# Base parts placed freely in a layer's sum, two element passes moved to ScalarE, and a new order of work

## What was changed

- On ScalarE rather than VectorE: the evacuation of a's sum (`evacuate_a`) and the normalisation of x (`normalise_x`). The evacuation of y stays on ScalarE and now also waits for e's silu of the tile before.
- On TensorE the base part of a layer may stand anywhere in its sum of eight basis parts: a's stands after basis 2 and not 6, d's after 3 and not 6, z's after 2 and not 6, e's after 1. For e the base part is a step of its own, and the adding of the d branch, which waits for a transfer, stands after basis 5 with its own semaphore `d_added`, on which the reload of yd0 and the transposing of d's output now wait.
- The step lists of all four engines are in a new order; their rounds start at another step, and the first period is -1 and not -2. x is loaded and normalised for the next tile at another place.

No matmul, product or transfer is added or removed. In the diff, lines removed from the step lists are cut (the lists are shown above).

```diff
@@ -559,6 +559,7 @@
     rstd_ready = each("rstd_ready", "pazde")
     spread = each("spread", "pazde")
     moved = each("moved", "azde")
+    d_added = sem("d_added")
     u_ready = each("u_ready", "pazde")
     y_summed = sem("y_summed")
     y_ready = sem("y_ready")
@@ -613,8 +614,8 @@
     def periods(eng, body):
-        first, last = 4, NT - 2
-        for t in range(-2, first):
+        first, last = 4, NT - 1
+        for t in range(-1, first):
             body(t, False)
         with eng.Fori(first, last) as t:
             body(t, True)
@@ -725,7 +726,7 @@
         def load_yd0(t):
             gate(y_stored, 128 * (t + 1))
-            gate(based["e"], t - 1)
+            gate(d_added, t - 1)
             for s in range(2):
                 sp.dma_start(view(yd0, s * W, [[2 * W, 2], [1, W]]),
                              dram(ysc, s * HALF, [[W, P], [8 * ROW, 2], [1, W]])).then_inc(yd0_loaded, 16)
@@ -779,23 +780,23 @@
                     sp.dma_start(dst, fo[p0:p0 + 16, :].rearrange("p (a w) -> p a w", a=4)).then_inc(o_stored, 16)
         def body(t, fresh):
+            if live(t + 1):
+                load_x(t + 1)
             if live(t):
                 store_y(t)
+                load_yd0(t)
             if live(t - 1):
                 store_a(t - 1)
             if live(t):
-                load_yd0(t)
                 load_ya(t)
-            if live(t - 2):
-                load_fo(t - 2)
             if live(t - 1):
                 store_d(t - 1)
+            if live(t - 2):
+                store_result(t - 2)
+            if live(t - 1):
                 load_ad_d(t - 1)
                 load_ad_a(t - 1)
-            if live(t + 2):
-                load_x(t + 2)
-            if live(t - 2):
-                store_result(t - 2)
+                load_fo(t - 1)
         periods(sp, body)
         sp.wait_ge(o_stored, 128 * NT)
@@ -846,11 +847,16 @@
             act.wait_ge(centred[name], t + 1)
             A(u[name][:, :], flat(), ACT.Copy).then_inc(moved[name], 1)
+        def normalise_x(t):
+            act.wait_ge(x_loaded, 80 * (t + 1))
+            A(xt[:, :], xt[:, :], ACT.Identity, bias=gs[:, 1:2], scale=gs[:, 0:1]).then_inc(xn_ready, 1)
         def evacuate_y(t):
             act.wait_ge(y_summed, t + 1)
             if not known(t) or t >= 1:
                 act.wait_ge(centred["e"], t)
                 act.wait_ge(y_stored, 128 * t)
+                act.wait_ge(s_ready["e"], t)
             A(y[:, :], flat(), ACT.Identity, bias=part("bp")).then_inc(y_ready, 1)
         def evacuate_a(t):
@@ -883,63 +889,67 @@
         def body(t, fresh):
             if fresh:
...
+                before[0] = ("a", t - 1)
+            if live(t - 2):
+                power("e", t - 2, 0)
+            if live(t - 1):
+                root("a", t - 1)
+            if live(t - 2):
+                square("e", t - 2, 1)
+            if live(t - 1):
+                deviation("d", t - 1)
+            if live(t - 2):
+                power("e", t - 2, 1)
+            if live(t - 1):
+                square("a", t - 1, 0)
+                root("d", t - 1)
+                ratios("a", t - 1)
+                power("a", t - 1, 0)
+                move("e", t - 1)
+                square("a", t - 1, 1)
+                power("a", t - 1, 1)
+            silus(t - 1)
+            if live(t - 1):
+                square("d", t - 1, 0)
             if live(t):
                 evacuate_y(t)
             if live(t - 1):
+                ratios("d", t - 1)
+                power("d", t - 1, 0)
+            if live(t - 2):
+                move("z", t - 2)
+                deviation("z", t - 2)
+            if live(t - 1):
                 square("d", t - 1, 1)
             if live(t - 2):
                 root("z", t - 2)
             if live(t - 1):
+                evacuate_a(t - 1)
                 deviation("e", t - 1)
                 power("d", t - 1, 1)
                 root("e", t - 1)
+            if live(t + 1):
+                normalise_x(t + 1)
             if live(t - 2):
                 square("z", t - 2, 0)
                 ratios("z", t - 2)
                 power("z", t - 2, 0)
+            if live(t + 1):
+                deviation("p", t + 1)
+            if live(t - 2):
                 square("z", t - 2, 1)
             if live(t + 1):
...
+                root("p", t + 1)
             if live(t - 2):
                 power("z", t - 2, 1)
...
+            if live(t):
+                move("a", t)
             if live(t - 1):
                 square("e", t - 1, 0)
+                ratios("e", t - 1)
             if live(t):
                 move("d", t)
...
                 deviation("a", t)
...
         act.wait_ge(w_ready, 1)
         act.preload_act_table_set("natural_log_exp_and_others")
@@ -1083,7 +1093,7 @@
         def transpose_out(t):
             dve.wait_ge(basis_used, used("d", t))
-            wait(dve, based["e"], t)
+            wait(dve, d_added, t)
             dve.wait_ge(yd_ready, 2 * (min(t + 2, NT) if known(t) else t + 2))
             for q in range(4):
                 nc.vector.transpose(view(do, 1024 * (q // 2) + 256 * (q % 2), [[16, 16], [512, 2], [1, 16]]), acc[:, q, :]).then_inc(do_ready, 1)
@@ -1107,59 +1117,54 @@
         def body(t, fresh):
             if live(t - 1):
...
                 product("d", t - 1, 0)
                 product("d", t - 1, 1)
...
                 product("d", t - 1, 2)
             if live(t - 2):
                 apply("z", t - 2)
+            if live(t):
+                transpose_yd(t)
             if live(t - 1):
                 product("d", t - 1, 3)
+                apply("e", t - 1)
                 product("d", t - 1, 4)
...
                 product("d", t - 1, 5)
...
             if live(t - 2):
                 product("z", t - 2, 0)
...
             if live(t - 1):
                 transpose_out(t - 1)
             if live(t - 2):
                 product("z", t - 2, 1)
+                residual_weights(t - 2)
                 product("z", t - 2, 2)
                 product("z", t - 2, 3)
                 product("z", t - 2, 4)
...
                 product("z", t - 2, 5)
             if live(t - 1):
                 product("e", t - 1, 0)
+            if live(t - 2):
+                evacuate_out(t - 2)
+            if live(t):
+                apply("a", t)
+            if live(t - 1):
                 product("e", t - 1, 1)
...
                 product("e", t - 1, 2)
                 product("e", t - 1, 3)
                 product("e", t - 1, 4)
                 product("e", t - 1, 5)
             if live(t):
+                apply("d", t)
                 product("a", t, 0)
+            if live(t - 1):
+                evacuate_z(t - 1)
+            if live(t + 1):
+                apply("p", t + 1)
+            if live(t):
+                product("a", t, 1)
+                product("a", t, 2)
+                product("a", t, 3)
+                product("a", t, 4)
+                product("a", t, 5)
         setup()
         periods(dve, body)
@@ -1287,61 +1292,39 @@
             shift_rows(fb_w)
             base("z", t).then_inc(based["z"], 1)
+        def base_e(t):
+            base("e", t).then_inc(based["e"], 1)
         def others_e(t):
...
             gate(ad_d_loaded, 128 * (t + 1))
...
+            tiles(acc, eye, ad_d, start=False, stop=False).then_inc(d_added, 1)
         def body(t, fresh):
             if fresh:
...
+                last[0] = (logged["z"], t - 1)
+            if live(t - 1):
                 basis("a", t - 1, 7)
             if live(t - 2):
...
                 spread_out("z", t - 2)
             if live(t - 1):
                 basis("d", t - 1, 0)
                 basis("d", t - 1, 1)
+                variance("e", t - 1)
                 basis("d", t - 1, 2)
...
                 basis("d", t - 1, 3)
                 spread_out("e", t - 1)
+                others_d(t - 1)
+            if live(t + 1):
+                centre("p", t + 1)
+            if live(t - 1):
                 basis("d", t - 1, 4)
                 basis("d", t - 1, 5)
                 basis("d", t - 1, 6)
...
                 basis("d", t - 1, 7)
             if live(t + 1):
                 variance("p", t + 1)
+            if live(t):
+                centre("a", t)
             if live(t - 2):
                 basis("z", t - 2, 0)
                 basis("z", t - 2, 1)
@@ -1349,23 +1332,24 @@
             if live(t):
                 centre("d", t)
             if live(t - 2):
+                others_z(t - 2)
                 basis("z", t - 2, 3)
                 basis("z", t - 2, 4)
                 basis("z", t - 2, 5)
             if live(t):
...
+                variance("a", t)
             if live(t - 2):
                 basis("z", t - 2, 6)
...
                 basis("z", t - 2, 7)
             if live(t):
                 spread_out("a", t)
             if live(t - 1):
                 basis("e", t - 1, 0)
```

(79 more changed lines are left out.)

## What the kernel has to compute

```python
# layer 0: x = x + conv5x5(groupnorm(x))          x: (4, 32, 512, 512) float32
# layer 1: x = x + kan(groupnorm(x)), kan on windows of 8 x 8 pixels x 32 channels:
def _fastkan(x, ln_g, ln_b, ws, wb, bb):
    ln = _layernorm(x, ln_g, ln_b)
    basis = jnp.exp(-((ln[..., None] - GRID) / DENOM) ** 2)     # 8 grid points
    flat = basis.reshape(*basis.shape[:-2], -1)
    return flat @ ws.T + jax.nn.silu(x) @ wb.T + bb

y = _layernorm(wins, pn_g, pn_b)
a = y.reshape(b, WS, WS, c, S).transpose(0, 2, 3, 1, 4).reshape(b, WS * c, WS * S)
a = _fastkan(a, ...)          # k1, 16 wide; then transposed back
d = y.reshape(b, WS, WS, c, S).transpose(0, 1, 3, 2, 4).reshape(b, WS * c, WS * S)
d = _fastkan(d, ...)          # k2, 16 wide; then transposed back
e = _fastkan(y.reshape(b, WS * WS, C), ...)       # k3, 32 wide
z = a + d + e
z = _fastkan(z.reshape(b, WS * WS, C), ...)       # k4, 32 wide
out = z + wins
```

## The kernel as it stood

| | before |
|---|---|
| median of 3 runs | 12905.98 us (12898.44 to 12928.18) |
| profiled execution | 12944.9 us, span 12943.2 us |
| PE busy | 11032.0 us (85%) |
| DVE busy | 10815.0 us (84%) |
| ACT busy | 9995.6 us (77%) |
| PEld busy | 4936.7 us (38%) |
| granted TensorE clock, mean | 0.949 |

### One profiled run, no edit

One profiled execution on the slowest core, in us unless ns is written; L12 is line 12 of the kernel. 1 busy time (PEld: TensorE's weight loads), 2 busy tenths in 40 slices (PEclk: granted clock), 3 DMA queues, 4 the chain that ended last, 5 costly groups with the idle time before them and its releaser, 6 DMA issues.

```text
span 12943.2 us, 485526 instructions
## 1 busy us (share of the span) xinstructions
PE 11032.0 (85%) x210378; PEld 4936.7 (38%) x210378; DVE 10815.0 (84%) x8174; ACT 9995.6 (77%) x6534; POOL 704.4 (5%) x1160
## 2 busy tenths in 40 slices
PE   6777758888888888888888888888888888888888
PEld 2333323334344433334333433343433334433433
DVE  3444439999999999998999988899998999999998
ACT  4555548888888888888888887888888888888887
POOL 3333320000000000000000000000000000000000
PEclk8888879999999999999999999999999999999999
DMA  6566635655555555555555555555555555555654
GB/s 158 164 167 169 169 101 122 132 123 114 126 132 127 119 120 129 130 122 114 129 131 123 122 120 131 116 122 127 132 125 114 124 132 127 122 118 128 132 126 99
DMA packets 796528, 1662.84 MB, mean 128 GB/s; under 512 B 178225, under 2 KB 178578, under 8 KB 745458
## 3 DMA queue, kind: packets, MB, share of 16 engines
q1 hardware_dynamic: 737394, 1499.36, 52.7%
q0 software_dynamic: 57344, 134.33, 2.9%
HBM read 961.66 MB, written 671.10 MB: 126 GB/s over the span
## 4 chain that ended last, share of the span: by engine, by line
PE 57%; DVE 13%; issue 10%; SPq 3%; ACT 2%; DMA 1%; DVEq 0%; ACTq 0%
PE acc L1190 30%; PE acc L1269 11%; PE ln L1190 6%; PE ln L1225 4%; DVE prod L1105 3%; PE ln L1215 3%; DVE ud L1064 2%; PE ln L1228 2%; DVE fo L1041 2%; DVE uz L1064 2%; DVE yd L1089 2%; DVE yd L1081 2%; DMA yd<-ysc 1%; PE acc L1279 1%; ACT anchor L823 1%
## 5 line engine op out<-in xcount | busy, mean ns | idle before, releaser
L1105 DVE SCALAR_TENSOR_TENSOR prod<-ratio,prod 128x2048 f32<-128x2048 f32 x2048 | 4684.1, 2287 | 217.1 <-PE acc L1190 69.3
L1105 DVE SCALAR_TENSOR_TENSOR prod<-ratio,anchor 128x2048 f32<-128x2048 f32 x1024 | 2341.8, 2287 | 217.1 <-PE acc L1190 117.4
L1190 PE MATMUL acc<-prod,cst 32*32 32x512 f32 x49152 | 2416.0, 648 | 44.4 <-issue 35.8
L823 ACT ACTIVATE anchor<-anchor 128x2048 f32<-128x2048 f32 x1024 | 1943.1, 1898 | 0.1
L434 PE MATMUL pc<-X,gband 32*32 32x512 f32 x24320 | 1235.9, 724 | 251.6 <-DVE Y L359 136.2
L359 DVE SCALAR_TENSOR_TENSOR Y<-smap,nrm,pc 128x512 f32<-128x512 f32 (+1 forms) x768 | 529.8, 742 | 970.0 <-PE pc L434 969.4
L1190 PE MATMUL acc<-anchor,cst 32*32 32x512 f32 x16384 | 857.9, 681 | 485.1 <-DVE yd L1089 238.9
L1190 PEld LDWEIGHTS acc<-prod,cst 32*32 32x32 f32 x49152 | 913.9, 107 | 847.1 <-issue 666.9
L1190 PE MATMUL acc<-prod,wa 32*32 32x512 f32 x24576 | 1007.2, 599 | 0.0
L1215 PE MATMUL ln<-sq,s 128*32 128x256 f32 (+1 forms) x9216 | 704.6, 417 | 341.2 <-ACT sq L840 149.8
L1190 PE MATMUL acc<-prod,wd 32*32 32x512 f32 x24576 | 980.1, 598 | 0.4 <-issue 0.4
(11 more groups left out here) (177 smaller groups left out, 17735.9 us busy)
## 6 DMA issues: line engine op xcount, KB each, us to landing
xt<-y SPq DMA_DIRECT2D x512, 256.0 KB, 4.4
ysc<-y SPq DMA_DIRECT2D x1024, 128.0 KB, 2.9
yd<-ysc SPq DMA_DIRECT2D x256, 512.0 KB, 5.7
ya<-ysc SPq DMA_DIRECT2D x512, 256.0 KB, 5.8
asc<-ya SPq DMA_DIRECT2D x512, 256.0 KB, 3.9
dsc<-yd SPq DMA_DIRECT2D x256, 512.0 KB, 4.4
yd<-dsc SPq DMA_DIRECT2D x1024, 128.0 KB, 4.5
z<-asc SPq DMA_DIRECT2D x1024, 128.0 KB, 7.5
```

Of the source, the lines that this page charges most:

```text
L823: A(anchor[i][:, :], anchor[i][:, :], ACT.Exp, scale=-1.0).then_inc(anchor_ready, 1)
L1105: STT(out=prod[slot][:, :], in0=ratio[name][:, :], scalar=RATIO_MAX, in1=src[:, :], op0=ALU.min, op1=ALU.mult).then_inc(prod_ready, 1)
L1190: ins = MM(dst[32 * j:32 * j + 32, q, :], weights[32 * q:32 * q + 32, :], src[32 * q:32 * q + 32, 512 * j:512 * j + 512], start=start, sto ...
```

## A guess before measuring

Phase 2 was taken as close to bound by DVE, PE and ACT at once, DVE fullest. Saving 2.3 to 3.3 us a tile over 128 tiles, 290 to 420 us, gave 12560 us, range 12300 to 12900.

## On the chip

Slower: a run takes 0.88% more time than it did.

| | before | after |
|---|---|---|
| median | 12917.08 us (12898.44 to 12931.26, 4 runs) | 13032.97 us (12995.68 to 13058.63, 4 runs) |
| ratio to before, 95% interval | | 1.0088 [1.0059, 1.0117] |
| profiled execution, span | 12943.2 us | 12994.0 us |
| PE / DVE / ACT busy | 11032.0 / 10815.0 / 9995.6 us | 10996.6 / 10355.6 / 10495.8 us |
| one tile of phase 2 (mean distance of the starts of two passes that write z, the input of layer z; 3000 to 12500 us) | 85.94 us | 86.46 us |

The kernel became 0.9% slower. The profiled execution of the changed kernel is the fastest of its four, so the two profiles differ by 51 us where the medians differ by 116 us. The work moved as meant: of 9500 us in phase 2 DVE is busy 8238 us and not 8681, ACT 8171 and not 7789. PE is busy about as before. First view: busy time in stretches of the changed kernel, to be held against the earlier trace rows; columns as there.

What follows compares the result with a forecast made beforehand.

Steps and rivals of the forecast that it cites:

- the gain of 290 to 420 us: Phase 2: a tile takes 2.3 to 3.3 us less, over 128 tiles 290 to 420 us; phase 1 untouched.
- the sizes of the moved work: Phase 2, per tile: DVE falls from 78.3 to 74.6 us; ACT takes 3.9 us more, reaching 74.5.
- the step from the floor to the time: Phase 2: floor about 76 us from 78.3; fullest engine busy 91 to 92%, so 82.5 to 83.5 us a tile.
- the new places of the base parts: Phase 2: ready PE work during waits; per tile PE 1.9 us (transposing), DVE 1.9 (z sum), ACT 3.2 (p's centring).
- the way to the slower side: Phase 2: a's sum on full ACT delays d's sum on PE, about 1 us a tile net, 13030 us; chance 0.17.

## Looking back

### Why the prediction was wrong

**The main cause.** The changed kernel is 0.9% slower since TensorE (PE) stands longer without anything that the profile shows to wait for, most of it at the head of its loop of four tiles: 2.07 us a tile against 1.52, 0.55 us more, while a tile of the profiled executions became 0.52 us longer (85.94 to 86.46). These are read as waits for instructions. What shows it: with only TensorE's loop unrolled over eight tiles in place of four, and so half as many loop heads, the changed kernel took 0.9996 [0.9983, 1.0009] of the time of the kernel before and not 1.0088; the same edit gave the kernel before only 0.4% (0.9962). At the head PE stands 5.9 to 7.8 us in the new order and 2.8 to 4.4 us in the old, once in four tiles, and ACT and DVE stand behind it. So more than half of the slowdown goes with half of the heads; with eight tiles a pass 0.34% is left. Across the seven kernels in which only the loop, its head or the whole change differs, a tile less these waits is 84.3 to 84.8 us. PE's own work and the granted clock do not set the two apart: 76.0 and 75.8 us a tile, at 0.97 both times. The profiles' tiles show the unrolling of the changed kernel at half the size that the timed runs do (0.42 us against about 0.9 us a tile), in part because the profiled execution of the changed kernel was its fastest; so the size of the share is less sure than its sign.

The Trainium skill, "Runtime: NRT & Kernel Launch", section "Instruction fetch mechanics", says that prefetch is sequential and that a taken branch to code outside the present window stalls until it is fetched, and that instructions come in blocks of 16 KiB. The trace agrees: packets of about 16 KB on the instruction queue, and a stall once per pass of the loop.

The waits at the loop heads explain most of the 0.9%. That the gain of 290 to 420 us did not come has another reason, the step below: what is left of a tile, 84.4 us, did not change at all.

**Right: the sizes of the moved work.** DVE was to fall from 78.3 to 74.6 us a tile and ACT to rise to 74.5. Measured over phase 2: DVE 74.9 (8238 us in 109.9 tiles), ACT 74.3.

**Wrong: the step from the floor to the time.** The prediction said that the fullest engine would again be busy 91 to 92% of a tile, so a tile of 82.5 to 83.5 us. DVE's relief turned into waiting: it stood 673 us of 9500 before and 1143 us after. The tile was bound through PE: it worked 76.0 us a tile before and 75.8 after, and stood for other engines and transfers 8.1 us before (899 us) and 8.6 us after (942 us). Together these did not shrink, so neither could the tile. A share of one engine was carried over to another as if it were a constant; PE had stood at 88% all along.

**Wrong: that the new places of the base parts would fill the waits for the transposing and the z sum.** Those named did shrink: PE's for the transposing of d's output from 204 us to nothing, DVE's for the sum of layer z from 209 to 98 us, ACT's for the centring of p from 352 to 69 us. Others took their place: PE waits 1.7 us a tile for the reload of d's branch (186 us), 1.0 for DVE to empty the sum of e into z (105 us), 0.8 for a's sum emptied on ACT (91 us). That emptying into z in turn waits 2.6 us for a's reload, queued behind the result's store. With the store put later that wait vanished, but the time did not fall (ratio 1.0135). PE's waits for other engines and transfers fell from 8.6 to 6.4 us a tile, but its waits for instructions rose from 2.07 to 4.06 us with PE's program unchanged, and its own work from 75.8 to 77.2 us at a granted clock of 0.95 and not 0.97.

**Wrong in its mechanism: the way to the slower side.** The prediction had it that the a sum, emptied on the full ACT, would hold d's sum on PE by about 1 us a tile, for 13030 us. The measured 13032.97 us is as named and that wait is 0.8 us, but the match is luck, since it isn't the cause: with both passes back on DVE in the new order the kernel took 1.0466 of the time before, much more. The move alone in the old order took 1.0145. So the parts of the change can't be added: at the places tried the move gains 3.7% in the new order and costs 1.4% in the old. And the new order needs its early base parts; with them back at the ends of the sums it took 1.0924.

**What stays open.** What sets the length of a stall. Two things are shown: half as many heads shorten the sum, and another order of the transfers lengthens it with the same program. But moving the head of the changed loop to where few data moved cut the wait there to 3.0 us and brought one of 5.2 us in the middle of the pass (ratio 1.0133), at d's variance it brought others (1.0115), and in the old order a head among transfers, at a share of 99% in one pass, waited 3.6 us at most and 2.1 in the mean (0.9974). That some of those heads passed in under 1 us says that the branch and what belongs to it do not cost the long stalls by themselves; that they are fetches is inferred, since the profile doesn't tie a packet of instructions to a wait. How the loop's code falls into packets of 16 KB changes with each of these edits and was not varied alone. Nor is it shown what keeps the changed kernel 0.34% behind the old one when both have eight tiles a pass; PE waits 0.46 us a tile more for instructions there too, which would be about that size, but no run takes the rest of these waits away.

### What to carry to other kernels

When three engines are all about 80% busy or more, as here, look for the one whose work and waits add up to the whole tile (here TensorE, not the fullest), and ask whether the change shortens its sum: add up, for that engine, work, waits for others and waits for its own instructions, and say which of the three the change lowers. A new order of work also moves the head of an unrolled loop and the bursts of transfers against each other; look at the rows "<- issue" once per pass, and try another unrolling of the loop before judging the order. Parts of a change that were made for each other must be judged together, since each alone can show the other sign.

### What was not expected of the hardware

- TensorE waited 2.8 to 7.8 us, as it seems for instructions, at the head of a loop of four tiles (about 345 us), and halving the number of heads gave 0.4% in one order and 0.9% in the other.
- Moving one store in the order of the transfers about doubled TensorE's waits for instructions, from 227 to 440 us of 9500, and the granted clock fell from 0.97 to 0.95.
- The pass that normalises x took 1.34 us on VectorE and 2.08 us on ScalarE; emptying a's sum from PSUM took 2.35 and 1.96 us.
